# Attention into experts: a routing plan in single operations over three steps, and Wo's matmul ahead of the last scores

## The diff under test

On VectorE, `head_plan` and `head_tables` are cut into ten pieces of one or two operations, each called at a named place inside steps 29, 30 and 31 (`counts`, `weighing`, `weighed`, `squared`, `finish`, `between`). Each piece waits for all plan operations issued before it. The two new places are `weighed` (after `coef`) and `squared` (after `vvsum`). The table of bases, which ended the work between steps 30 and 31, is now written after step 31's `vvsum`. On TensorE, step 32 issues Wo's matmul ahead of the scores instead of behind them.

```diff
+SUMS = (E - 1).bit_length()
...
+                if "weighed" in aside:
+                    aside["weighed"]()
...
+                if "squared" in aside:
+                    aside["squared"]()
...
+            def sum_once(at, reach):
+                settle()
+                plan(dve.tensor_tensor(ends[:, 1 - at, PAD0:], ends[:, at, PAD0:], ends[:, at, PAD0 - reach:-reach],
+                                       ALU.add))
...
-            def head_plan():
+            def head_whole():
                 settle()
                 plan(dve.tensor_copy(plan_i[:, :], counts[:, :]))
+
+            def head_blocks():
                 settle()
                 plan(dve.tensor_scalar(plan_i[:, :], plan_i[:, :], 7, None, ALU.arith_shift_right))
+
+            def head_ends():
                 settle()
                 plan(dve.tensor_copy(ends[:, 0, PAD0:], plan_i[:, :]))
+
+            def head_growth():
                 settle()
                 plan(dve.tensor_scalar(growth[:, :], ends[:, 0, PAD0:], -float(P), float(REGION), ALU.mult, ALU.add))
-                settle()
-                at = sums_of(ends)
+                sum_once(0, 1)
+
+            def head_passed():
+                settle()
+                at = SUMS % 2
                 plan(dve.tensor_scalar(taken[:, :], ends[:, at, PAD0:], float(HEAD), None, ALU.min))
                 plan(dve.tensor_tensor(passed_head[:, :, :],
                                        ends[0:1, at, PAD0:].unsqueeze(1).broadcast_to([1, HEAD, E]),
                                        slot_row[0:1, :].unsqueeze(2).broadcast_to([1, HEAD, E]), ALU.is_lt))
-                settle()
...
-            attention_step(HEADT + 5, 5, aside=(("counts", head_counts),))
-            head_plan()
-            attention_step(HEADT + 6, 6)
-            head_tables()
-            attention_step(HEADT + 7, 7)
+            attention_step(HEADT + 5, 5, aside=(("counts", head_counts), ("weighing", head_whole), ("finish", head_blocks),
+                                                ("between", head_ends)))
+            attention_step(HEADT + 6, 6, aside=(("counts", head_growth), ("weighing", lambda: sum_once(1, 2)),
+                                                ("weighed", lambda: sum_once(0, 4)), ("finish", lambda: sum_once(1, 8)),
+                                                ("between", head_passed)))
+            attention_step(HEADT + 7, 7, aside=(("counts", head_experts), ("weighing", head_bases),
+                                                ("weighed", head_places), ("squared", head_table)))
...
                 if isinstance(i, int) and i == NT:
+                    need(pe, s["l1_ok"], i)
+                    project(w, p)
                     before_scores()
                     all_scores()
-                    need(pe, s["l1_ok"], i)
-                    project(w, p)
                     return
```

More of the change, by code:

```diff
@@ L926, in settle, with sums_of_ends @@
                 dve.wait_ge(s["plan"], done[0])
[L928 to L933, removed]
-                    settle()
-                    at, reach = 1 - at, 2 * reach
-                return at
+            def sum_once(at, reach):
+                settle()
+                plan(dve.tensor_tensor(ends[:, 1 - at, PAD0:], ends[:, at, PAD0:], ends[:, at, PAD0 - reach:-reach],
+                                       ALU.add))
+            def sums_of_ends():
+                for n in range(SUMS):
+                    sum_once(n % 2, 2 ** n)
+                settle()
+                return SUMS % 2
             count = bank(7)[0:NSLOT, 384:384 + E]
@@ L957, in head_plan, with head_experts @@
                                        slot_row[0:1, :].unsqueeze(2).broadcast_to([1, HEAD, E]), ALU.is_lt))
+            def head_experts():
                 settle()
-            def head_tables():
                 plan(dve.tensor_reduce(expert_head[:, :], passed_head[:, :, :], AX.X, ALU.add))
@@ L963, in head_tables, with head_bases @@
                                        growth[0:1, :].unsqueeze(1).broadcast_to([1, HEAD, E]), ALU.mult))
+            def head_bases():
                 settle()
@@ L966, in head_tables, with head_places @@
                 plan(dve.tensor_reduce(base_head[:, :], risen_head[:, :, :], AX.X, ALU.add))
+            def head_places():
                 settle()
@@ L969, in head_tables, with head_table @@
                                               ALU.mult, ALU.add))
+            def head_table():
                 settle()
@@ L984, in plan_counts @@
                 settle()
-                return sums_of(ends)
+                return sums_of_ends()
             def plan_slots(at):
```

## What the kernel has to compute

```python
def _L0_attn_ref(x, wq, bq, wk, bk, wv, bv, wo, bo):       # 16 heads of 16
    q, k, v = proj(wq, bq), proj(wk, bk), proj(wv, bv)
    attn = softmax(einsum('bhqd,bhkd->bhqk', q, k) / sqrt(hd))
    o = einsum('bhqk,bhkd->bhqd', attn, v)
    align = sum(o * v, -1) / (sum(v * v, -1) + EPS)
    o = o - align * v
    return einsum('bsd,ed->bse', o, wo) + bo

def _L0_ffn_ref(h, router_w, w1, b1, w2, b2):              # 14 experts, 256 -> 512 -> 256
    assignments = argmax(x @ router_w)
    weights = softmax(x @ router_w)[assignments]
    hid = gelu(einsum('nd,edf->nef', x, w1) + b1)
    all_out = einsum('nef,efd->ned', hid, w2) + b2
    return all_out[assignments] * weights

x = x + xattn(layernorm(x), ctx_768, ...)
x = x + attn(layernorm(x), ...)
x = x + ffn(layernorm(x), ...)
```

## Baseline

| | |
|---|---|
| time, median of 3 (lowest to highest) | 508.0 us (506.61 to 508.39) |
| profiled execution: time, span | 506.74 us, 504.7 us |
| granted TensorE clock, mean | 0.998 |
| TensorE busy, whole span | 97% |
| VectorE, ScalarE, GpSimd busy | 67%, 66%, 49% |
| TensorE busy, 325.14 to 332.27 us | 7.13 of 7.13 us |
| TensorE busy, 316.68 to 325.14 us | 7.38 of 8.46 us |
| TensorE busy, 332.27 to 338.75 us | 4.83 of 6.48 us |
| one Wo group in step 32: start to next work | 337.74 to 338.75 us |
| first-layer weights, slot records: issue to landing, median in 328 to 345 us | 4.1 us, 2.8 us |

### Profiler output for the unedited kernel

The page is one execution under the profiler, slowest core; times in us unless marked ns, Lnnn a source line. Parts: engine busy times, 40 slices in busy tenths (PEclk is TensorE's granted clock), DMA queues, the critical chain, the costliest instruction groups (busy, mean ns, idle before and its releaser), DMA issues.

```text
span 504.7 us, 14219 instructions
## 1 busy us (share of the span) xinstructions
PE 491.6 (97%) x4278; PEld 396.4 (79%) x4279; DVE 335.8 (67%) x1027; ACT 335.1 (66%) x814; POOL 246.0 (49%) x432
## 2 busy tenths in 40 slices
PE   8999999998999999999999999989999999999995
PEld 6545555566888888888888888768989999999995
DVE  3566665657889989898998999988553233233232
ACT  2766666569998899889888988876453433433432
POOL 2468754344344465565646556542763323333333
PEclk9999999999999999999999999999999999999999
DMA  8969997500001222322232112154657666675630
GB/s 311 272 194 291 281 314 189 172 1 2 1 3 38 85 69 75 95 95 65 77 94 79 35 59 64 56 191 149 205 197 243 199 222 210 202 224 181 199 125 19
DMA packets 35682, 70.41 MB, mean 140 GB/s; under 512 B 6753, under 2 KB 22243, under 8 KB 35633
## 3 DMA queue, kind: packets, MB, share of 16 engines
q1 hardware_dynamic: 31744, 60.72, 39.9%
q0 software_dynamic: 3456, 8.85, 4.6%
q10 hardware_dynamic: 432, 0.26, 0.2%
HBM read 58.93 MB, written 11.61 MB: 140 GB/s over the span
## 4 chain that ended last, share of the span: by engine, by line
PE 86%; DVE 4%; issue 4%; ACT 2%; POOL 2%; DMA 1%; SPq 0%; POOLq 0%; ACTq 0%; DVEq 0%
PE psum L1524 13%; PE psum L1537 12%; PE psum L1450 10%; PE psum L1429 6%; PE psum L1416 5%; PE psum L1408 5%; PE psum L1479 5%; PE psum L1276 5%; PE psum L1376 5%; PE psum L1338 3%; PE psum L1347 3%; PE psum L1295 3%; PE psum L1298 3%; PE psum L1351 3%; PE psum L1316 2%
## 5 line engine op out<-in xcount | busy, mean ns | idle before, releaser
L1524 PEld LDWEIGHTS psum<-arena,ring 128*128 128x128 f32 x640 | 77.2, 192 | 3.4 <-issue 1.4
L1524 PE MATMUL psum<-arena,ring 128*128 128x128 f32 x640 | 78.2, 275 | 0.8 <-issue 0.8
L1537 PE MATMUL psum<-w_s,arena 128*128 x320 | 75.9, 381 | 0.0
L1025 DVE TENSOR_TENSOR arena<-psum,tok 128x256 f32<-128x256 f32 x40 | 17.0, 424 | 85.4 <-PE psum L1537 84.1
L1209 ACT ACTIVATE arena<-psum 128x256 f32<-128x256 f32 x40 | 15.4, 384 | 86.9 <-PE psum L1276 59.0
L549 POOL TENSOR_TENSOR ov<-o_n,v_s 128x256 f32<-128x256 f32 x32 | 26.1, 816 | 76.2 <-DVE o_n L789 76.2
L1537 PEld LDWEIGHTS psum<-w_s,arena 128*128 128x128 f32 x320 | 57.8, 190 | 6.5
L1175 ACT ACTIVATE arena<-kT,head_mask 128x256 f32<-128x256 f32 x128 | 59.2, 530 | 0.0
L607 POOL DMA_INDIRECT out<-arena,token_of x40 | 39.9, 998 | 19.5 <-POOL token_of L599 14.3
L1215 ACT ACTIVATE arena<-psum,b_s 128x128 f32<-128x128 f32 x160 | 45.4, 374 | 3.8 <-PE psum L1524 2.2
L1139 ACT ACTIVATE arena<-arena 128x1024 f32<-128x1024 f32 x32 | 33.8, 1057 | 19.5 <-DVE arena L907 19.5
(11 more groups left out here) (206 smaller groups left out, 1095.9 us busy)
## 6 DMA issues: line engine op xcount, KB each, us to landing
ring<-w SPq DMA_DIRECT2D x40, 512.0 KB, 3.6
w_s<-ctxT SPq DMA_DIRECT2D x15, 768.0 KB, 8.3
w_s<-w SPq DMA_DIRECT2D x16, 448.0 KB, 3.3
slot_rec<-routed SPq DMA_DIRECT2D x40, 132.0 KB, 3.2
tok<-x SPq DMA_DIRECT2D x16, 256.0 KB, 8.5
w_s<-xT SPq DMA_DIRECT2D x12, 256.0 KB, 6.0
routed<-pad_rec SPq DMA_DIRECT2D x1, 1980.0 KB, 8.9
tok<-b SPq DMA_DIRECT2D x14, 128.0 KB, 3.0
```

The source lines that it names most:

```text
L1524: mm = pe.matmul(hid_bank(p)[:, f * P:(f + 1) * P], w1_s[:, r, c * F + f * P:c * F + (f + 1) * P], xgT[:, p, c * P:(c + 1) * P], start=c = ...
L1537: mm = pe.matmul(bank(2 + q, D), hidT[:, q, f * P:(f + 1) * P], w2_s[:, bass.ds(e * (FC * D) + f * D, D)], start=f == 0, stop=f == FC - 1)
```

## On the chip

About level: a run takes 0.37% less time than it did.

The kernel after takes 505.94 us (median of 6, 505.15 to 506.57) against 507.99 us (median of 6, 506.61 to 508.97) in the same comparison: a ratio of 0.9963, 95% interval 0.9945 to 0.9982, that is 0.9 to 2.8 us less. The two profiled executions took 506.14 and 506.74 us, so they stand only 0.6 us apart; the one of before was 1.25 us faster than its median.

A forecast was written before the change was run, and what follows sets the result against it. TensorE and VectorE were taken to limit in turns, with 2.65 us of TensorE idle around the plan; the late table held the gain to about 1.3 us: 508.0 less 1.3 is 506.7 us, range 505.0 to 508.2.

The forecast's parts named there:

- likeliest class: Whole kernel: time within 0.5% of before, chance 0.78, against 0.19 for faster and 0.03 for slower by over 0.5%.
- Wo's matmuls, moved into a wait: TensorE before the last scores: Wo's 1.0 us moves into the remaining wait; first slot's turned tokens ready 1.6 us earlier.
- Step 31's centring then ends about 0.6 us earlier: VectorE, step 31: with the plan spread and the logits some 1.2 us earlier, the centring ends about 0.6 us earlier.
- and so do the last scores: TensorE, after step 31's centring: the last scores also come about 0.6 us earlier.
- 2.2 us in place of 3.3 us: VectorE's spread plan: about 0.5 us in step 29, 0.8 in step 30, 0.9 in step 31.
- The logits wait: TensorE, step 30: the 1.08 us of idle time should go, since the logits come some 1.2 us earlier.
- The late table: Table of bases, step 31: ready near 332.3 instead of 330.02; first slot's weights issued 2.1 us later, landing near 338.5.
- The limit that it was to set on the gain: Slot 0's first layer: weights landing near 338.5, against a start at 339.84 before, hold the gain to about 1.3 us.
- The slower outcome that was feared: Later table delays slot 0's record and weights into the busiest DMA stretch: first layer near 341, time 509.2 us.

## Looking back

### Why the prediction was right, and where its steps missed

**The outcome.** Forecast was 506.7 us, 1.3 us below 508.0, in a range of 505.0 to 508.2, with most weight on a change within 0.5%. Measured were 505.94 us and a ratio of 0.9963 (0.9945 to 0.9982), 0.9 to 2.8 us less. Direction, range and likeliest class hold. That the size fits is in part luck: the forecast had the first layer of slot 0 start 1.3 us earlier, and in the traces, counted from step 29's scores, it starts 0.4 us earlier.

**The main cause is Wo's matmuls, moved into a wait.** Wo is the output projection of attention. The forecast said that its 1.0 us of work on TensorE would fit in what is left of the 1.57 us of idle time ahead of the last scores. In the main it did: Wo runs from 335.83, the last scores start at 336.91 (336.71 before), and slot 0's tokens are turned at 337.94 instead of 338.75. With this move alone, and the plan left in its two blocks, the kernel took 505.84 us, ratio 0.9963 (0.9940 to 0.9985), the ratio of the full change. What the forecast left out is that Wo has a wait of its own: it starts 1.00 us after TensorE began to turn the attention output, when ScalarE has copied the result, so 0.56 us of the idle time stays. The last scores then start behind Wo at 336.91, 0.28 us after the centring of step 31 was done (336.63), so they wait for Wo and no more for the centring. By these rows a centring earlier by itself would have moved nothing; no run here moves it alone.

**The step that missed: "Step 31's centring then ends about 0.6 us earlier", "and so do the last scores".** The centring is VectorE's subtraction of the maxima from the scores. It ended 0.07 us later (336.63 against 336.56), and the last scores started 0.20 us later. With the plan spread and Wo left behind the scores, the kernel took 507.39 us, ratio 1.0014 (0.9988 to 1.0039): no gain of the spread is seen, and 0.6 us is the most that the interval allows. The step rested on an estimate that the plan would cost VectorE 2.2 us in place of 3.3 us; that is 1.1 us less, and why 0.6 us of it should reach the centring was not worked out. From the start of step 29's first operation (`rsum`) to the start of step 31's centring VectorE took 22.54 us after (312.92 to 335.46) and 22.41 us before (312.97 to 335.38), with the same work: the spread plan cost as much as the two blocks.

The waits between dependent operations did go, but others came, for the pieces were set beside GpSimd's operations. `growth`, the first of four running sums and `risen` are operations of the plan on tiles of 45x14 and 1x154 numbers. Between two steps GpSimd had stood idle and growth took 0.17 us; behind the normalised attention output (`o_n`), whose result starts GpSimd's multiplication, it took 0.70 us, the first sum 0.65 us and risen 0.83 us, each until GpSimd's operation ended or 0.16 us past it. With a cast of 0.52 us and a minimum (`taken`) of 0.40 us these five lasted 3.10 us, 2.1 us more than the same five before, and that is more than the 1.1 us to be saved. When growth, the first sum and risen were put ahead of `o_n`, they took 0.10, 0.17 and 0.29 us, two other small operations that now met GpSimd grew from 0.15 to 0.60 and 0.70 us, and the stretch from step 29's scores to step 31's centring shrank from 18.84 to 17.89 us. So the hold by GpSimd is shown by moving the operations. It could have been foreseen: in the trace before, one operation on 128x4 numbers lasted 0.49 us beside a GpSimd multiplication, against a median of 0.16 us over its eight instances.

The Trainium skill, page "SBUF — State Buffer", section "Who interferes with whom", says that VectorE and GpSimd share a pair of SBUF ports, which the one that starts first holds for a whole instruction, and that a VectorE operation with two SBUF inputs meets only a GpSimd operation that reads SBUF, one in a two-port mode any. The traces agree with it in part. The sum (two inputs) was held by GpSimd's addition (0.65 us) and not while an indirect DMA was issued (0.15 us at 325.70, within 325.17 to 326.34), whereas taken (one float input) was held by such an issue (0.40 us). But an integer shift of the same shape wasn't held by the issue that ran from 317.67 (0.15 us at 317.87), nor a cast to float by that from 318.98 (0.10 us at 319.37). The sum, the shift and the cast began 0.53, 0.20 and 0.39 us into an issue and taken 0.58 us, so these runs don't tell whether the kind of operation or its place within the issue decides.

**The logits wait.** TensorE stood idle 1.08 us in step 30 for the logits, a VectorE result. Forecast: "The 1.08 us should go", the logits coming 1.2 us earlier. They came 0.45 us earlier (323.09 against 323.54), since growth and the first sum, which now lasted 1.35 us together, stood right in front of them; 0.39 us of wait stayed. What was won there was lost in the next step to a wait of 0.41 us for the exponentials, because the last plan pieces of step 30 stand between the maxima and the centring that the exponentials need, and put 0.55 us there (327.22 to 327.77). Counted between the starts of TensorE's operations, 0.66 us was won at the logits, 0.27 us was lost ahead of them (step 29's turning of probabilities starts 5.32 us after that step's scores, against 5.05) and 0.57 us behind them (330.32 less 328.86 is 1.46 us, against 0.89).

**The late table.** SyncE needs the plan's table of bases before it issues slot 0's first-layer weights. Forecast: ready near 332.3, weights issued 2.1 us later, landed near 338.5. The table was written at 333.10 and the weights issued at 335.36, each about 1 us later than forecast. The held operations account for it: with growth, the first sum and risen ahead of `o_n`, the table came 0.96 us earlier (15.52 us after step 29's scores, against 16.48). The limit that it was to set on the gain was real but small: TensorE loaded slot 0's first weights 0.32 us after it was free to, in the kernel after, at 339.33, and those weights, issued at 335.36, took 3.9 us to land, until about 339.3. That is where the forecast's limit bound: 339.36 and not 338.5. With Wo's move alone and the table at its early place there was no such gap, though TensorE was ready as early (22.25 us after step 29's scores, against 22.39 in the kernel after). The slower outcome that was feared, a first layer near 341, did not come; it started at 339.36.

**The size.** From step 29's scores to the first layer, the traces give 23.16 us before, 22.74 after, 22.35 with Wo's move alone, 23.31 with the spread alone: 0.4 us for the full change and 0.8 us for Wo alone. The timed gains (1.9 us, interval 0.9 to 2.8, and 1.9 us, interval 0.8 to 3.0) lie higher. One trace is one execution, and that of before was 1.25 us faster than its median, and that of after 0.20 us slower, so the two traced executions stand only 0.6 us apart. Why the runs of one kernel differ by this much stays open, and so does how much of the timed gain lies outside this stretch. Whether the spread costs the full change 0.4 us, as the traces show, is below what the times resolve.

### What to carry to other kernels

Fill a bottleneck engine's wait with work of its own that is already due and ready: one group of 1.1 us moved into a 1.6 us wait brought all of the gain here that the times resolve. Look also for when that work's own input is ready: here 0.56 us of the wait stayed. When small VectorE operations are spread through a step to hide their waits, look at GpSimd's timeline for each place, since an operation of 0.15 us can become 0.7 us beside it, and try them ahead of the instruction that starts GpSimd: here that shortened the traced stretch by 0.95 us, a gain that the times didn't resolve. And a piece of work that feeds a DMA shouldn't be spread so thin that the DMA starts later: here its consumer, slot 0's first layer, was the very thing that was to come earlier.

### What the runs showed of the hardware that was not expected

- Small VectorE operations of the plan (45x14, 1x154 and 1x11 numbers) lasted 0.30 to 0.83 us, in place of 0.10 to 0.30, where they began while certain GpSimd operations ran, and ended within 0.2 us of the end of these. Operations with an input in PSUM kept their length (the `counts` operation at 313.86 in the kernel after, 0.16 us, within GpSimd's 313.70 to 314.53), and so did reductions (in the kernel before, the one into `dot` at 324.11, 0.42 us, beside GpSimd's operation of 323.83 to 324.55; 0.40 us with GpSimd idle, at 331.68 in the kernel after).
- A chain of dependent small operations starts one every 0.20 us (before, nine of them from 320.24 to 321.83), while an operation that doesn't depend on the one before it starts 0.08 us after it (321.83 and 321.91 before, 313.86 and 313.94 after). So a spread saves some 0.1 us an operation at best, and one meeting with GpSimd, which added 0.5 us to growth, takes back the saving of some five.
